# The z convolution of a selective-scan mixer as shifted products on TensorE in three of four chunks

**Trace summary.** One profiled execution on the slowest core, in us unless ns is written; L12 is line 12 of the kernel. 1 busy time (PEld: TensorE's weight loads), 2 busy tenths in 40 slices (PEclk: granted clock), 3 DMA queues, 4 the chain that ended last, 5 costly groups with the idle time before them and its releaser, 6 DMA issues.

```text
span 1332.1 us, 25943 instructions
## 1 busy us (share of the span) xinstructions
PE 1270.7 (95%) x8634; PEld 894.7 (67%) x8634; DVE 935.0 (70%) x3610; ACT 903.3 (68%) x2511; POOL 775.7 (58%) x852
## 2 busy tenths in 40 slices
PE   7799779999998999999999999999999999999997
PEld 4255356667754676777777677786787877776655
DVE  5888998867759687857667354688587678656254
ACT  6748799878675788766777666557678757765131
POOL 1898886658538576666575666436534434433435
PEclk9669999999999999999999999999999999999999
DMA  8652100110043000012200200301010002001430
GB/s 280 173 149 76 32 2 2 57 57 1 1 123 106 1 1 1 2 57 73 65 2 1 64 1 1 130 1 65 12 74 1 2 20 70 1 1 56 119 96 24
DMA packets 26373, 66.76 MB, mean 50 GB/s; under 512 B 2944, under 2 KB 7808, under 8 KB 25472
## 3 DMA queue, kind: packets, MB, share of 16 engines
q1 hardware_dynamic: 26240, 65.10, 16.4%
HBM read 61.74 MB, written 3.34 MB: 49 GB/s over the span
## 4 chain that ended last, share of the span: by engine, by line
PE 79%; DVE 9%; ACT 5%; POOL 3%; issue 2%; DMA 1%; POOLq 0%; SPq 0%; DVEq 0%; ACTq 0%
PE bank L1217 69%; PE bank L1221 10%; ACT arena L1669 3%; DVE arena L1936 2%; DVE arena L2127 2%; ACT L1669 1%; DVE stats L1939 1%; DVE stats L1950 1%; ACT bank L1669 1%; DVE arena L2193 1%; POOL arena L2499 1%; POOL stats L2490 1%; POOL arena L2567 1%; DVE arena L2191 0%; ACT X L1669 0%
## 5 line engine op out<-in xcount | busy, mean ns | idle before, releaser
L1669 ACT ACTIVATE arena<-arena 128x256 f32<-128x256 f32 (+4 forms) x804 | 355.6, 447 | 31.6 <-DVE arena L2193 14.6
L1669 ACT ACTIVATE arena<-bank 128x512 f32<-128x512 f32 (+3 forms) x358 | 194.6, 570 | 199.7 <-PE bank L1217 143.7
L1217 PE MATMUL bank<-XT,W 128*128 128x512 f32 (+1 forms) x720 | 288.3, 532 | 0.3 <-DVE arena L1936 0.2
L1217 PEld LDWEIGHTS bank<-W,arena 128*128 128x128 f32 x1888 | 229.3, 192 | 43.7 <-issue 32.4
L2514 POOL TENSOR_TENSOR arena<-arena 128x512 f32<-128x512 f32 (+2 forms) x108 | 170.7, 1594 | 139.0 <-DVE arena L1936 65.3
L1217 PE MATMUL bank<-W,arena 128*128 128x128 f32 (+1 forms) x1888 | 239.6, 277 | 4.3 <-DVE arena L2127 3.8
L1217 PE MATMUL bank<-arena 128*32 128x128 f32 (+8 forms) x2864 | 219.9, 333 | 7.4 <-DVE arena L2205 4.0
L2566 POOL TENSOR_TENSOR arena<-arena 128x256 f32<-128x256 f32 x192 | 119.5, 622 | 178.4 <-DVE arena L2199 177.6
L1217 PEld LDWEIGHTS bank<-arena 128*32 128x32 f32 (+4 forms) x2864 | 147.0, 150 | 79.3 <-issue 52.4
L2567 POOL TENSOR_TENSOR arena<-arena 128x512 f32<-128x512 f32 x192 | 200.0, 1042 | 0.0
L1221 PE MATMUL bank<-CF,arena 128*128 128x128 f32 x1312 | 183.6, 278 | 12.2 <-POOL arena L2567 7.2
(11 more groups left out here) (153 smaller groups left out, 1709.8 us busy)
## 6 DMA issues: line engine op xcount, KB each, us to landing
arena<-rws SPq DMA_DIRECT2D x44, 512.0 KB, 5.7
arena<-rep SPq DMA_DIRECT2D x62, 256.0 KB, 5.1
arena<-rws SPq DMA_DIRECT2D x8, 384.0 KB, 11.1
W<-w SPq DMA_DIRECT2D x1, 2692.0 KB, 9.4
W<-w SPq DMA_DIRECT2D x1, 2316.0 KB, 9.3
W<-w SPq DMA_DIRECT2D x1, 2124.0 KB, 9.0
XT<-wkq SPq DMA_DIRECT2D x4, 512.0 KB, 5.2
W<-w SPq DMA_DIRECT2D x1, 2005.0 KB, 15.4
```

Source lines behind the costliest of these rows:

```text
L1217: return e.matmul(o, lhsT, rhs, start=start, stop=stop, skip_group_check=True)
L1669: return e.activation(o, a, func, **kw)
```

**Timings so far.**

- median of 3 runs: 1326.44 us (1324.71 to 1334.17)
- profiled execution: 1333.95 us
- its span: 1332.1 us
- PE busy: 1270.7 us (95%)
- DVE / ACT / POOL busy: 935.0 / 903.3 / 775.7 us
- chain that ended last: PE 79%, DVE 9%, ACT 5%, POOL 3%, issue 2%

**Computes.**

```python
xz = jnp.einsum('bld,ed->ble', x, in_proj_w)
xs, zs = jnp.split(xz, 2, axis=-1)
xc = jax.nn.silu(_dwconv_same(jnp.swapaxes(xs, 1, 2), conv_x_w, conv_x_b))   # 4 taps, per channel
zc = jax.nn.silu(_dwconv_same(jnp.swapaxes(zs, 1, 2), conv_z_w, conv_z_b))
u = jnp.swapaxes(xc, 1, 2)
... # delta, B and C from u; a scan over l with a state of 16 for each channel; y
y = jnp.concatenate([y, jnp.swapaxes(zc, 1, 2)], axis=-1)
return jnp.einsum('ble,de->bld', y, out_proj_w)
```

**Modification.** In chunks 0, 1 and 2 the step ("0.in", 1) (one product, four DVE passes, silu) becomes ("0.in", 2): four shifted products by PE into one bank, and silu straight from the bank by ACT. Chunk 3 keeps the DVE form. For this the z taps join the x taps in the first weight transfer (512 more columns of 128 partitions, 262 KB) and "0.w" multiplies twice as many elements (128 x 1024 in place of 128 x 512). All turns of the kernel are given anew (not shown), with some changed costs in the table PARTS, which serves to assign PSUM banks.

```diff
-     ("alog", 16), ("win", 256), ("xbc", 256), ("xdt", 128), ("dtw", 128), ("tap", 512)],
+     ("alog", 16), ("win", 256), ("xbc", 256), ("xdt", 128), ("dtw", 128), ("tap", 1024)],
...
+SHIFTED = (3,)
+def second_in(c):
+    return 1 if c in SHIFTED else 2
...
-        add("0.in", 1, ("0.bc", 0))
+        add("0.in", second_in(c), ("0.bc", 0), *([] if c in SHIFTED else [("0.w", 0, PREP)]))
...
-        add("0.y", 0, ("0.in", 1), ("0.ac", 3))
+        add("0.y", 0, ("0.in", second_in(c)), ("0.ac", 3))
...
-    ("0.n", 0, 0): (11, 15, 16, 19, 26), ("0.in", 0, 0): (29, 38, 90, 104, 120), ("0.dt", 0, 0): (39, 46, 54), ("0.dr", 0, 0):
+    ("0.n", 0, 0): (13, 15, 16, 19, 21), ("0.in", 0, 0): (26, 33, 106, 127), ("0.dt", 0, 0): (42, 47, 56), ("0.bc", 0, 0): (68,
...
+        def gated(c):
+            return after("zc", "0.in", c, 1) if c in SHIFTED else emptied(u("b", "0.in", c, 2))
...
                 elif name == "0.in":                      # PE
                     b, ps = first(name, c, n)
                     on.wait_ge(*emptied(u("T", "0.n", c)))
-                    if n:
+                    if n == 1:
                         mm(ps[:, :], wt(0, "win")[:, 128:256], s0(c, 1)).then_inc(full[b.i], 1)
                         continue
                     on.wait_ge(*after("taps", "0.w", PREP))
                     o3, x3 = ...
                     for k in (1, 0, 2, 3):
-                        tap = wt(0, "tap")[:, k * 128:(k + 1) * 128]
+                        tap = wt(0, "tap")[:, k * 256 + 64 * n:k * 256 + 64 * n + 128]
                         lo, hi = max(0, 1 - k), 256 - max(0, k - 1)
                         ins = mm(o3[:, :, lo:hi], tap, x3[:, :, lo + k - 1:hi + k - 1], k == 1, k == 3)
...
-                    if n:                                  # ACT
+                    if n == 1:
                         on.wait_ge(*emptied(b))
                         act(s0(c, 7), s0(c, 7), ACT.Silu, bias=wt(0, "czb")).then_inc(has["zc"], 1)
                     else:
                         on.wait_ge(*filled(b))
-                        act(s0(c, 6), bank[b.i][:, :], ACT.Silu, bias=wt(0, "cxb")).then_inc(done[b.i], 1)
+                        act(s0(c, 7 if n else 6), bank[b.i][:, :], ACT.Silu, bias=wt(0, "czb" if n else "cxb")).then_inc(done[b.i], 1)
...
                     taps = wt(0, "tap").rearrange("p (k e) -> p k e", k=4)      # DVE, "0.w"
-                    tt(taps, taps, wt(0, "win")[:, 0:128].unsqueeze(1).to_broadcast([128, 4, 128]), ALU.mult).then_inc(has["taps"], 1)
+                    tt(taps, taps, wt(0, "win").unsqueeze(1).to_broadcast([128, 4, 256]), ALU.mult).then_inc(has["taps"], 1)
```

More of the change, by code:

```diff
@@ L172, in emits @@
     if name == "0.in":
-        return {"zc": (2, 1)} if n else {}
+        return {"zc": (2, 1)} if n == 1 else {}
     if name == "1.km":
@@ L360, in weight_steps @@
 def weight_steps():
-    loads = [("load", s, 0, [need for q in OVER[s] for c in range(NC) for need in ([("f", 0, c, q)] if q else [("0.in", 1, c, 0), ("0.dt", 0, c, 0)])]
+    loads = [("load", s, 0, [need for q in OVER[s] for c in range(NC) for need in ([("f", 0, c, q)] if q else [("0.in", second_in(c), c, 0), ("0.dt", 0, c, 0)])]
               + [("4.st", n, PREP, 0) for n in range(4) if s == 4]) for s in OVER]
@@ L377 @@
 TURNS = {
[34 rows of a table removed]
[L412 to L415, removed]
[50 rows of a table removed]
-        1875), ("1.a", 1, PREP): (61, 78, 81), ("2.t", 2, 0): (997, 1000, 1009, 1002, 1008, 1016, 1056, 1063, 1067, 1062, 1066,
[22 rows of a table removed]
-        (2062, 2067, 2073, 2078, -2080), ("3.b", 3, PREP): (392, 396), ("3.p", 3, PREP): (394, 417, 427, 433, 447, 457, 481, 491),
[46 rows of a table removed]
-        (2572, 2575), ("f", 4, 3): (2577, 2579, 2581, 2583, -2585), ("load", 4, PREP): (1240,), ("4.c", 4, PREP): (1304,), ("4.b",
-        4, PREP): (1312, 1328), ("5.r", 5, 0): (1976, 1979, 1983, 1992), ("5.wt", 5, 0): (1998, 2007), ("5.up", 5, 0): (2003,
[15 rows of a table removed]
-        ("load", 5, PREP): (1880,), ("6.qk", 6, 0): (2623, 2628, 2660, 2656, 2666, 2669, 2829, 2833, 2835, 2913, 2915, 2937, 3009,
[53 rows of a table removed]
-        3665, 3670, 3672), ("load", 6, PREP): (2587,), ("6.a", 6, PREP): (2614,), ("6.b2", 6, PREP): (2737, 2752), ("7.up", 7, 0):
[22 rows of a table removed]
-        7, PREP): (2920,)}
[34 rows of a table added]
+        0, PREP): (6,), ("0.f", 0, PREP): (7, 10), ("0.a", 0, PREP): (8, 11, 12), ("0.b", 0, PREP): (41, 55), ("4.l", 0, PREP):
+        (73, 131, 288, 195), ("4.k", 0, PREP): (110,), ("4.a", 0, PREP): (201, 211, 156, 166, 323, 355, 219, 238), ("4.g", 0,
+        PREP): (216, 224, 170, 174, 366, 386, 293, 299), ("4.st", 0, PREP): (274, 176, 391, 301), ("1.n", 1, 0): (381, 385),
[50 rows of a table added]
+        1844), ("1.e", 1, 3): (1853,), ("f", 1, 3): (1855, 1858, 1863, 1868, 1872), ("1.a", 1, PREP): (58, 64, 66), ("2.t", 2, 0):
[22 rows of a table added]
+        ("3.x", 3, 3): (2033,), ("3.o", 3, 3): (2050, 2058), ("f", 3, 3): (2060, 2065, 2069, 2075, -2077), ("3.b", 3, PREP): (387,
+        393), ("3.p", 3, PREP): (388, 414, 432, 437, 442, 457, 484, 493), ("4.qk", 4, 0): (1303, 1321, 1306, 1309, 1315, 1319,
[46 rows of a table added]
+        2580, -2582), ("load", 4, PREP): (1237,), ("4.c", 4, PREP): (1285,), ("4.b", 4, PREP): (1297, 1323), ("5.r", 5, 0): (1973,
[15 rows of a table added]
+        ("5.e", 5, 3): (2897,), ("f", 5, 3): (2900, 2906, 2909, 2911, 2914), ("load", 5, PREP): (1877,), ("6.qk", 6, 0): (2620,
[53 rows of a table added]
+        3613, 3645, 3651), ("6.e", 6, 3): (3654,), ("f", 6, 3): (3655, 3659, 3662, 3666, 3669), ("load", 6, PREP): (2584,),
+        ("6.a", 6, PREP): (2611,), ("6.b2", 6, PREP): (2734, 2749), ("7.r", 7, 0): (3703, 3712, 3715, 3716), ("7.up", 7, 0):
[21 rows of a table added]
+        3941), ("7.e", 7, 3): (3944,), ("g", 7, 3): (3945, 3946, 3947), ("load", 7, PREP): (2917,)}
@@ L1141, in stage_over @@
                     else:
-                        on.wait_ge(*after("zc", "0.in", c, 1))
+                        on.wait_ge(*gated(c))
                         on.wait_ge(*filled(u("b", "0.dt", c)))
@@ L2136, in _ @@
                     on.wait_ge(*filled(b))
-                    on.wait_ge(*filled(u("b", "0.in", c, 1)))
+                    on.wait_ge(*filled(u("b", "0.in", c, second_in(c))))
                     stt(s0(c, 1), s0(c, 6), wt(0, "dp"), bank[b.i][:, :], ALU.mult, ALU.add).then_inc(done[b.i], 1)
@@ L2596, in lay_out @@
                 "czb": cols(L("conv_z_b")), "dtb": cols(L("dt_proj_b")), "dp": cols(L("Dp")),
-                "ln2g": cols(L("ln2_g")), "ln2b": cols(L("ln2_b")), "tap": np.tile(L("conv_x_w")[:, 0, :].T.reshape(1, 512), (128, 1)), "tz": L("conv_z_w")[:, 0, :],
+                "ln2g": cols(L("ln2_g")), "ln2b": cols(L("ln2_b")), "tap": np.tile(np.concatenate([L("conv_x_w")[:, 0, :].T, L("conv_z_w")[:, 0, :].T], axis=1).reshape(1, 1024), (128, 1)), "tz": L("conv_z_w")[:, 0, :],
                 "alog": L("A_log").reshape(16, 8, 16).transpose(2, 1, 0).reshape(128, 16), "win": L("in_proj_w").T,
```

**Estimate beforehand.** The prediction took PE to bound the kernel from about 270 us on, with idle time before that. It summed 1326 + 8 (products) + 1 (start) - 11 (idle) = 1324 us, with 1313 to 1337 in 8 of 10 cases.

**Effect.** Run time stayed within half a per cent, down by 0.33%.

The changed kernel takes 1323.7 us (median of 20 runs, 1317.44 to 1328.23) against 1326.26 us (20 runs, 1324.62 to 1334.7). The ratio is 0.9967, 95% interval 0.9953 to 0.998: a gain of 0.2 to 0.5%. The medians differ by 2.6 us and the means (1322.8 against 1327.9 us) by 5.1, because the times of the kernel before fall in groups, near 1325, 1330 and 1334 us; the ratio lies between the two. The profiled execution took 1322.22 us (span 1320.4 us, mean granted clock of PE 0.976); the one of the kernel before took 1333.95 us at 0.970, while most of its executions have 0.974 to 0.979 and 1325 to 1330 us. So the two traces, 11.7 us apart, differ by some 7 to 9 us more than the kernels do.

A forecast was written before the change was run, and what follows sets the result against it.

The forecast's parts named there:

- The change acts in the first 270 us; elsewhere PE is full: Whole kernel: PE busy 230.19 us of the first 270, idling some 40; between 535 and 800 us busy 264.21 of 265.
- PE gets about 8 us of work: Chunks 0, 1 and 2: one z product becomes four, adding 2.6 to 2.8 us to PE per chunk, about 8 in all.
- 11 of the 40 us of PE's idle time go: First 270 us: DVE's relief and z products filling existing gaps together remove 11 of PE's 40 us of idle.
- a part comes because DVE's passes stood in the way of scans: First 270 us: idle shrinks by the part of DVE's 8.5 us that delayed scans for which PE waited.
- The new order can lay the z products into idle time: First 270 us: the z product has slack until the mixer's output, so it can go into PE's 40 us of idle.
- The first transfer delays the start by up to 1 us: Kernel start: the larger first transfer, 262 KB at 280 GB/s, delays the first product by up to 1 us.
- The strongest way to a slower kernel, 1333 us, with the products paid and the gaps left: First 270 us: gaps set by latencies without DVE work; only 2 us of idle go, 8 us of products add: 1333 us.
- PE's work plus PE's idle time: Whole kernel: total time is this sum; work grows by 8 us, the start by 1, idle shrinks by 11.
- the low clock of two slices: Slices 2 and 3, in the front: low clock listed among latencies that might set the gaps, leaving only 2 us of idle removed.

**Why the time came out at 1324 us: right, with one term missing.**

The change is two things: z convolved on PE instead of DVE in three chunks, and a new order of turns. Two parts of the time are told apart below: the clock loss, time x (1 - PE's mean granted clock), and the rest, time x clock. The front is the first 270 us. "Plus or minus" is a 95% interval of a difference of means.

**Neither part alone is shown to bring a gain; the two together do.** With the swap alone, in the order before, the kernel took 1334.2 us (ratio 1.0050, slower). With the new order alone and the DVE passes kept it took 1325.9 us (ratio 0.9983, interval 0.9960 to 1.0005: no difference shown, though a part of the gain is not excluded). Both together take 1323.7 us (0.9967, interval 0.9953 to 0.998).

The main cause of the measured outcome is that PE idles less in the front: 39.8 us before, 39.4 with the swap alone, 34.3 with the new order alone, 29.5 with both (one trace each, that of the order alone being its shortest execution). The order does about half of it. The other half needs both, for two reasons that the experiments show. In the new order PE has a wait of 2.93 us for ACT, and the three extra products of chunk 2 lie in it. There they cost nothing and keep PE's clock up: the eight records behind them take 1.99 us at a granted clock of 1.00, and 3.78 us at 0.50 where the three products were left out. And DVE's passes, which would stand behind these four products and ahead of the first scan, are gone: the first scan starts at 28.6 us, and at 31.7 with four products and the passes kept (30.3 in the kernel before). In the two parts of the time, the order took 8.8 us from the rest (1295.0 to 1286.2 us) and lost 6.5 us to the clock; the swap gave those 6.5 back and cost 3.6 in the rest.

Point by point:

- *The change acts in the first 270 us; elsewhere PE is full.* Right. Between 535 and 800 us PE is busy 264.21 of 265 us in both traces.
- *PE gets about 8 us of work.* Right in size at full clock: with the z product computed four times over in the old order and nothing taken from DVE, the kernel took 1333.6 us, 7.2 more by the medians, and the rest grew by 7.8. But PE's busy time in the two traces did not grow (1270.7 and 1270.2 us), as the clock was lower in the first.
- *11 of the 40 us of PE's idle time go.* Right in size: 39.8 us became 29.5.
- *Of that, a part comes because DVE's passes stood in the way of scans.* Only in the new order. In the old one, four products with the DVE passes took 1333.6 us and without them 1334.2: the relief was worth nothing that could be measured, as DVE then waited 7.37 us for PE. In the new order it was worth 2.6 us (plus or minus 2.5) with one product and about 7 with four.
- *The new order can lay the z products into idle time.* Right, but shown for chunk 2 alone: four products there and one in chunks 0 and 1 took 1320.4 us, against 1323.8 with one in all three and 1323.7 with four in all three.
- *The first transfer delays the start by up to 1 us.* Not seen: the first convolution product of chunk 2 starts at 9.81 us (10.14 before), and at 9.8 to 10.2 us in all six traces with the larger transfer, though the multiplication of the taps takes 1.22 us for 0.69.
- *The strongest way to a slower kernel, 1333 us, with the products paid and the gaps left.* That is what the swap alone measured, 1334.2 us, with 39.4 us of PE's idle time left in the front.

The step that failed is the form of the sum, "PE's work plus PE's idle time" with every product at its full-clock price. It left out that PE's speed in the front depends on its gaps, and named the low clock of two slices only as something that might hold gaps open. The clock loss is some 33 us in both kernels, so the term cancels in the total and the number came out right; but it is 39.6 us with the new order alone, a kernel that a sum without the term would have put 9 us below the one before. That 1324 was met to 0.3 us is in part luck: the 1 us at the start was not there, and the gain is 2.6 us by the medians and 5.1 by the means. What the granted clock shows: with the new order, no DVE passes and one product in the three chunks, PE waits 2.93 us until 25.6, and the clock is 0.78 over 20 to 30 us and 0.50 over 30 to 40; in the changed kernel PE has no wait over 0.4 us between 16.2 and 28 us, and the clock is 1.00 until 30 us and 0.64 over 30 to 40. The Trainium skill, in "TensorE: Matmul & The Clock Gate", section "What's actually happening", says that a gate lets pass a share of the clock's pulses by how busy PE has recently been, with 1.2 and 2.4 GHz as the two levels; these traces agree (0.50 and 1.00 in the rows at either level).

What stays open: how the new order earned its 8.8 us, turn by turn, was not taken apart; one sign is that the first product that sums scan outputs of chunk 2 starts at 46.0 us instead of 54.6, with the order alone as with both. Where most executions with the order alone lose their clock is open too, as its one trace is the shortest execution of twelve (1316.5 us). One product without DVE passes was not run in the old order. The turns of the DVE passes in the kernel with the new order alone were chosen by hand, so a better placing of them might bring it lower than 1325.9 us. Chunk 3 by PE was not tried.

**What to carry to other kernels.**

Price work moved onto an engine by the turn it gets, not by its duration: the same nine products cost 6 to 7 us in one order and nothing that could be measured in another, and the same relief of DVE was worth 0 to 7 us. Move work into a wait of that engine that exists already, and give the order and the swap separate runs, since their sum said nothing of either. On PE, look at the granted clock of the stretch before counting a gap closed as time won or a product added as time lost; the clock loss of each execution, time x (1 - granted clock), separates the two and takes most of the scatter with it.

**What the runs showed of the hardware that was not expected.**

PE's mean granted clock differs between executions of one and the same kernel and carries most of their scatter: the kernel before took 1324.7 us at 0.978 and 1334.4 us at 0.971. More work on PE can pay for itself: with three products more in a gap of 2.93 us the clock loss fell from 38.5 to 34.3 us (the difference plus or minus 2.8) and the kernel from 1323.8 to 1320.4 us (2.5 us by the means, plus or minus 2.0). Eight records over 32 rows took 1.99 us where PE had been kept busy (granted clock 1.00), and after that gap 3.78 us in one trace (0.50) and 3.14 us in another (0.61).
